# A transformer tower's front: class tile first, two projection banks, split weight quantisation, the rotation's addition on GpSimd

### Which function is being tuned?

```python
x = layernorm(x, ln1_g, ln1_b)                    # 768 numbers per patch
x = jnp.einsum('bhwp,pd->bhwd', x, W) + bias
x = layernorm(x, ln2_g, ln2_b)
x = x.reshape(b, HP * HP, DIM) + pe[None]
cls_tokens = jnp.broadcast_to(cls_token + cls_pos_embedding, (b, 1, DIM))
h = jnp.concatenate((cls_tokens, x), axis=1)
...
h = h + attn(_layernorm(h), w_qkv, w_proj, q_gain)
...
def ternary_weight(w, g=64):                      # of w_qkv (384 x 256) and of w_proj (256 x 256)
    wb = w.astype(jnp.bfloat16)
    wg = wb.reshape(-1, g)
    scale = jnp.clip(jnp.mean(jnp.abs(wg), axis=-1, keepdims=True), 1e-08)
    q = jnp.clip(jnp.round(wg / scale), -1, 1)
    wq = (q * scale).reshape(w.shape)
    return wb + jax.lax.stop_gradient(wq - wb)
...                                               # q and k: RMS norm per head, then
    return jnp.concatenate((x1 * cos + x2 * sin, x1 * -sin + x2 * cos), axis=-1)
```

### What was edited?

The class tile is projected first (`Z_TILE`), together with patch tile 0 in turn 1; patch tiles 1 to 8 follow in turns 2 to 9, so that the loop has one turn fewer. The projection alternates between two PSUM banks and comes ahead of the previous tile's head turning on TensorE. The rotation's last addition and the product `eps_var` move from VectorE to GpSimd. The ternary quantisation is split into the query-key-value columns, done early, and the output-projection columns, done in turn 9. The sum of the patch weights becomes a VectorE reduction and one matmul instead of six, and their centring stands ahead of the quantisation. GpSimd's addition of the bias row to the position table is cut in three, spread over the first turns.

```diff
-        XT, Y, HT, Z, QK = 0, 2, 3, 4, 5
+        Z_TILE = [NT - 1] + list(range(NT - 1))
+        XT, Y, HT, Z, QK = 0, 2, 3, [4, 6], 5
+        TERN_COLS, TERN_GROUPS = [slice(0, 3 * D), slice(3 * D, 5 * D)], [slice(0, 12), slice(12, 20)]
+        def z_items(i):
+            return [0, 1] if i == 1 else [i] if 2 <= i < NT else []
...
         def h_stats(t):
-                nc.vector.tensor_scalar(var_eps[:, t:t + 1], hst[:, t, 1:2], LN_EPS, None, ALU.add).then_inc(step.sem, step.one())
-                waited()
-                nc.vector.tensor_scalar(eps_var[:, t:t + 1], var_eps[:, t:t + 1], F32_EPS, None, ALU.mult).then_inc(h_var.sem, 1)
+                nc.vector.tensor_scalar(var_eps[:, t:t + 1], hst[:, t, 1:2], LN_EPS, None, ALU.add).then_inc(h_var.sem, 1)
...
         def z_rotated(n):
-                nc.vector.tensor_tensor(qkv_c[u], qkv_c[u], qkv_s[u], ALU.add).then_inc(step.sem, step.one())
...
         def row_scaled(n):
+                dve.wait_ge(rot_added.sem, rot_added.done(n))
...
+            def patch_total():
+                dve.wait_ge(patch_scaled.sem, patch_scaled.done(0))
+                nc.vector.tensor_reduce(patch_t, patch_c.rearrange("p k d -> p d k"), AX.X, ALU.add).then_inc(patch_totaled.sem, 1)
...  VectorE's order
+            patch_total()
             x_stats(0)
-            ternary_rounded()
             patch_weights()
-            x_stats(1)
-            for i in range(NT + 2):
-                if 0 <= i - 2 < NT:
-                    z_rotated(i - 2)
+            ternary_rounded(0)
+            patch_rows()
+            for i in range(NT + 1):
+                if i == 1:
+                    nc.vector.tensor_tensor(h[0:64, NT - 1, :], cls[:, 0, :], cls[:, 1, :], ALU.add).then_inc(cls_made.sem, 1)
+                    dve.wait_ge(cls_made.sem, cls_made.done(0))
+                    h_stats(NT - 1)
+                for n in z_items(i - 1):
+                    z_rotated(n)
+                for n in z_items(i - 1):
+                    row_factor(n)
                 if 1 <= i <= TOK:
                     h_stats(i - 1)
-                if 0 <= i - 2 < NT:
-                    row_scaled(i - 2)
+                for n in z_items(i - 1):
+                    row_scaled(n)
                 if i < TOK:
                     y_stats(i)
                 if i == 0:
-                    ternary_made()
...
+                    ternary_made(0)
+                    x_stats(1)
                 if i == 1:
                     qkv_weights()
                 if i + 2 < TOK:
                     x_stats(i + 2)
+                if i == TOK:
+                    ternary_rounded(1)
+                    ternary_made(1)
...  GpSimd
             def h_rstd(t):
+                nc.gpsimd.tensor_scalar(eps_var[:, t:t + 1], var_eps[:, t:t + 1], F32_EPS, None, ALU.mult)
                 nc.gpsimd.tensor_tensor(rstd[:, t:t + 1], var_eps[:, t:t + 1], minus_half[:, 0:1], ALU.pow).then_inc(h_rs_ready.sem, 1)
+            def rotation_added(n):
+                pool.wait_ge(rotated.sem, rotated.done(n))
+                nc.gpsimd.tensor_tensor(qkv_c[n % 2], qkv_c[n % 2], qkv_s[n % 2], ALU.add).then_inc(rot_added.sem, 1)
...
+            for i in range(NT + 1):
+                for n in z_items(i - 1):
+                    rotation_added(n)
...  TensorE
-            def projected(t):
-                if t >= 1:
-                    pe.wait_ge(rotated.sem, rotated.done(t - 1))
-                    pe.wait_ge(v_half.sem, v_half.done(t - 1))
+            def projected(n):
+                if n >= 2:
+                    pe.wait_ge(rotated.sem, rotated.done(n - 2))
+                    pe.wait_ge(v_half.sem, v_half.done(n - 2))
...
             def patch_sums():
-                for k in range(KP):
-                    mm = nc.tensor.matmul(psum[:, SUM, 0:D], ones, patch_c[:, k, :], start=(k == 0), stop=(k == KP - 1))
+                nc.tensor.matmul(psum[:, SUM, 0:D], ones, patch_t, start=True, stop=True).then_inc(patch_summed.sem, 1)
...
-                if i >= 2:
-                    heads_turned(i - 2)
-                if 1 <= i <= NT:
-                    projected(i - 1)
+                for n in z_items(i):
+                    if n >= 1:
+                        rows_turned(n)
+                    projected(n)
+                for n in z_items(i - 1):
+                    heads_turned(n)
+            ternary_proj_turned()
...  SyncE: the loads of the experts also wait for the last quantised columns
+            sp.wait_ge(tern_ready.sem, tern_ready.done(1))
```

More of the change, by code:

```diff
@@ L418, in h_stats, with z_rotated @@
                 waited()
-                nc.vector.tensor_scalar(var_eps[:, t:t + 1], hst[:, t, 1:2], LN_EPS, None, ALU.add).then_inc(step.sem, step.one())
-                waited()
-                nc.vector.tensor_scalar(eps_var[:, t:t + 1], var_eps[:, t:t + 1], F32_EPS, None, ALU.mult).then_inc(h_var.sem, 1)
-            def z_rotated(t):
-                u = t % 2
-                dve.wait_ge(z_squared.sem, z_squared.done(t))
+                nc.vector.tensor_scalar(var_eps[:, t:t + 1], hst[:, t, 1:2], LN_EPS, None, ALU.add).then_inc(h_var.sem, 1)
+            def z_rotated(n):
+                u, t = n % 2, Z_TILE[n]
+                dve.wait_ge(z_squared.sem, z_squared.done(n))
                 nc.vector.tensor_reduce(qkv_ss[:, u, :], qkv_sq[u].rearrange("p (g c) -> p g c", c=HD), AX.X, ALU.add).then_inc(ss_ready.sem, 1)
-                z = psum[:, Z, 0:ROT].rearrange("p (g c) -> p g c", c=HD)
+                z = psum[:, Z[u], 0:ROT].rearrange("p (g c) -> p g c", c=HD)
                 cc, ss = rot[:, t:t + 1, 0, :], rot[:, t:t + 1, 1, :]
@@ L431, in z_rotated, with row_factor @@
                 nc.vector.tensor_tensor(qkv_s[u][:, :, 8:16], z[:, :, 0:8], ss[:, :, 8:16].to_broadcast((P, HK, 8)), ALU.mult).then_inc(rotated.sem, 1)
-                waited()
-                dve.wait_ge(rotated.sem, rotated.done(t))
-                nc.vector.tensor_tensor(qkv_c[u], qkv_c[u], qkv_s[u], ALU.add).then_inc(step.sem, step.one())
-            def row_scaled(t):
-                u = t % 2
-                dve.wait_ge(sd_ready.sem, sd_ready.done(t))
+            def row_factor(n):
+                u = n % 2
+                dve.wait_ge(sd_ready.sem, sd_ready.done(n))
                 nc.vector.reciprocal(qkv_rg[:, u, :], qkv_sd[:, u, :]).then_inc(step.sem, step.one())
@@ L441, in row_scaled @@
                 nc.vector.tensor_tensor(qkv_rg[:, u, :], qkv_rg[:, u, :], gain[:, :], ALU.mult).then_inc(step.sem, step.one())
+            def row_scaled(n):
+                u = n % 2
                 waited()
-                if t >= 2:
-                    dve.wait_ge(qkT_turned.sem, qkT_turned.done(t - 2))
+                dve.wait_ge(rot_added.sem, rot_added.done(n))
+                if n >= 2:
+                    dve.wait_ge(qkT_turned.sem, qkT_turned.done(n - 2))
                 q_out = qk_row[u][:, 0:HEADS * HD].rearrange("p (b n d) -> p n b d", b=2, n=8)
@@ L451, in row_scaled, with ternary_rounded @@
                 nc.vector.tensor_tensor(k_out, k_in, k_scale, ALU.mult).then_inc(row_made.sem, 1)
-            def ternary_rounded():
-                dve.wait_ge(tern_copied.sem, tern_copied.done(0))
-                nc.vector.tensor_reduce(tern_sum[:, :], groups(tern_b), AX.X, ALU.add, apply_absolute_value=True).then_inc(step.sem, step.one())
+            def ternary_rounded(part):
+                c, g = TERN_COLS[part], TERN_GROUPS[part]
+                dve.wait_ge(tern_copied.sem, tern_copied.done(part))
+                nc.vector.tensor_reduce(tern_sum[:, g], groups(tern_b[:, c]), AX.X, ALU.add, apply_absolute_value=True).then_inc(step.sem, step.one())
@@ L456, in ternary_rounded @@
                 waited()
-                nc.vector.tensor_scalar(tern_scale[:, :], tern_sum[:, :], 1.0 / 64.0, 1.001172e-08, ALU.mult, ALU.max).then_inc(step.sem, step.one())
+                nc.vector.tensor_scalar(tern_scale[:, g], tern_sum[:, g], 1.0 / 64.0, 1.001172e-08, ALU.mult, ALU.max).then_inc(step.sem, step.one())
                 waited()
-                nc.vector.reciprocal(tern_inv[:, :], tern_scale[:, :]).then_inc(step.sem, step.one())
+                nc.vector.reciprocal(tern_inv[:, g], tern_scale[:, g]).then_inc(step.sem, step.one())
@@ L460, in ternary_rounded @@
                 waited()
-                nc.vector.tensor_tensor(groups(tern_v), groups(tern_b), spread(tern_inv[:, :]), ALU.mult).then_inc(step.sem, step.one())
+                nc.vector.tensor_tensor(groups(tern_v[:, c]), groups(tern_b[:, c]), spread(tern_inv[:, g]), ALU.mult).then_inc(step.sem, step.one())
                 waited()
-                nc.vector.tensor_scalar(tern_q, tern_v, 1.0, -1.0, ALU.min, ALU.max).then_inc(step.sem, step.one())
-            def ternary_made():
+                nc.vector.tensor_scalar(tern_q[:, c], tern_v[:, c], 1.0, -1.0, ALU.min, ALU.max).then_inc(step.sem, step.one())
@@ L466, in ternary_made @@
```

(117 more changed lines are left out.)

31 lines of the change are left out of this document (13 added, 18 removed).

### What does the profiler show before the change?

How to read it: one execution, slowest core, us unless ns; L and a number is a source line. 1 busy time by engine, 2 the same in 40 slices (tenths; PEclk the granted TensorE clock), 3 DMA queues, 4 the chain that set the end, 5 groups by cost and what they waited for, 6 DMA issues and landing times.

```text
span 567.8 us, 8905 instructions
## 1 busy us (share of the span) xinstructions
PE 417.8 (74%) x3188; PEld 306.4 (54%) x3189; DVE 324.3 (57%) x877; ACT 248.0 (44%) x515; POOL 141.4 (25%) x167
## 2 busy tenths in 40 slices
PE   4677884467798999999889993352596124699997
PEld 3545662256577886666556781221243013489996
DVE  3858875489844421223321217759898995645642
ACT  4235543246556311222222112495198566285661
POOL 3644443079901240000000064700000000213410
PEclk9969887569989899999999996575556555699999
DMA  8921111295005122111111080000000000000002
GB/s 287 405 103 17 20 15 17 43 420 222 2 1 226 45 101 84 55 38 49 46 31 35 20 305 28 0 1 3 1 1 0 1 2 2 1 1 0 1 20 70
DMA packets 19790, 38.59 MB, mean 68 GB/s; under 512 B 2136, under 2 KB 16164, under 8 KB 18340
## 3 DMA queue, kind: packets, MB, share of 16 engines
q1 hardware_dynamic: 18788, 35.41, 18.1%
q0 software_dynamic: 960, 2.62, 1.3%
HBM read 29.77 MB, written 7.01 MB: 65 GB/s over the span
## 4 chain that ended last, share of the span: by engine, by line
PE 52%; DVE 30%; ACT 8%; issue 6%; POOL 2%; DMA 1%; SPq 0%; DVEq 0%; ACTq 0%
PE psum L1247 10%; PE psum L1254 6%; PE psum L1279 5%; PE psum L2325 4%; PE psum L1293 3%; PE psum L2358 3%; DVE ring L846 2%; DVE att_den L853 2%; PE psum L926 2%; PE psum L610 2%; PE psum L2364 2%; PE psum L1271 1%; DVE att_max L849 1%; ACT experts L1653 1%; PE psum L2342 1%
## 5 line engine op out<-in xcount | busy, mean ns | idle before, releaser
L1247 PE MATMUL psum<-experts,ring 128*128 x136 | 64.3, 596 | 1.9 <-issue 1.2
L1079 DVE TENSOR_TENSOR ring<-ring,psum 128x512 f32<-128x512 f32 x17 | 11.7, 688 | 62.8 <-PE psum L1247 62.8
L1178 POOL DMA_INDIRECT front<-expert_results,slot_of x10 | 9.5, 950 | 125.0 <-DMA expert_results<-ring 122.2
L1254 PE MATMUL psum<-front,shared 128*128 128x256 f32 (+1 forms) x160 | 36.3, 382 | 0.0
L1247 PEld LDWEIGHTS psum<-experts,ring 128*128 128x128 f32 x136 | 23.3, 190 | 19.4 <-issue 19.3
L1254 PEld LDWEIGHTS psum<-front,shared 128*128 128x128 f32 x160 | 30.4, 197 | 3.7
L1279 PE MATMUL psum<-experts,ring 128*128 x136 | 32.1, 379 | 0.0
L1279 PEld LDWEIGHTS psum<-experts,ring 128*128 128x128 f32 x136 | 25.8, 190 | 10.3 <-issue 7.7
L1377 ACT COPY ring<-psum 128x512 f32<-128x512 f32 x17 | 10.0, 586 | 42.3 <-PE psum L1271 42.3
L2325 PE MATMUL psum<-experts 128*128 128x256 f32 (+1 forms) x120 | 27.2, 369 | 0.0
L590 PE MATMUL psum<-experts,ring 128*128 128x256 f32 x108 | 26.0, 392 | 0.8 <-DVE experts L485 0.8
(11 more groups left out here) (363 smaller groups left out, 1087.4 us busy)
## 6 DMA issues: line engine op xcount, KB each, us to landing
experts<-in_experts SPq DMA_DIRECT2D x8, 1536.0 KB, 12.6
experts<-in_x SPq DMA_DIRECT2D x9, 384.0 KB, 8.3
expert_rows<-zeros SPq DMA_DIRECT2D x1, 2176.0 KB, 15.2
ring<-expert_rows SPq DMA_DIRECT2D x17, 128.0 KB, 2.2
shared<-in_shared SPq DMA_DIRECT2D x1, 1536.0 KB, 18.0
experts<-in_ffn_q SPq DMA_DIRECT2D x1, 1536.0 KB, 7.1
experts<-in_ffn_s SPq DMA_DIRECT2D x1, 1536.0 KB, 11.4
experts<-in_pos_embed SPq DMA_DIRECT2D x1, 1152.0 KB, 9.1
```

Source lines behind the costliest of these rows:

```text
L1079: nc.vector.tensor_tensor(o, o, up_bank(g), ALU.mult).then_inc(hidden_done.sem, 1)
L1247: mm = nc.tensor.matmul(bank, sl_xT[t % 2][:, k, :], slot_w(t, block, k, F), start=(k == 0), stop=(k == KD - 1))
L1254: mm = nc.tensor.matmul(o[:, b, 0:w], shared_w(block, k, (2 * half + b) * P, P), moe_x(c)[:, k, 0:w], start=(k == 0), stop=(k == KD - 1))
```

### How long did it take before?

| What | Value |
|---|---|
| Time, median of 3 | 567.54 us (565.18 to 568.33) |
| Profiled execution | 569.89 us, span in the trace 567.8 us |
| Mean granted TensorE clock | 0.829 |
| Chain that ended last, by engine | PE 52%, DVE 30%, ACT 8%, issue 6%, POOL 2% |
| Busy in 40 to 60 us (of 20.00) | DVE 17.05, PE 14.96, ACT 10.85, POOL 7.82 |
| Busy in 80 to 100 us (of 20.00) | PE 12.02, DVE 10.20, ACT 8.63, POOL 6.79 |
| Busy in 100 to 110 us (of 10.00) | DVE 4.67, PE 4.16, ACT 2.32, POOL 0.00 |

### Faster or slower?

New time over old: 0.9832, so faster.

The kernel after takes 558.24 us (556.89 to 562.19, 10 runs) against 567.9 us (565.18 to 570.94, 10 runs) for the kernel before: ratio 0.9832, 95% interval 0.9803 to 0.9861. It is 9.7 us faster, inside the predicted range (548 to 559 us), but 4.7 us short of the predicted 553.5 us. The profiled execution took 559.64 us.

A forecast was written before the change was run, and what follows sets the result against it. In the first 110 us no engine is full; the tile's loop through VectorE, GpSimd, ScalarE and back sets the pace, VectorE busiest. Savings 2 + 4.2 + 7.8 = 14.0 us take 567.5 to 553.5 us, range 548 to 559.

The forecast's parts named there:

- The opening: Before the steady laps: earlier centring saves 3 us, rounding fewer columns 2.4, two tiles' rotations cost about 3; net 2 us.
- The laps: Six steady laps: moving the 0.49 us addition and 0.15 us epsilon product to GpSimd saves 0.7 us each, 4.2 us.
- The end: Last patch statistics to last head copy: one turn fewer 7.2 us, second bank 3 us, less moved rounding; net 7.8 us.
- The way to slower: GpSimd, in order, becomes the loop's longest member and the moved rounding falls wholly on the tail: about 573 us, chance 0.03.

### Why was the prediction right in direction and 4.7 us too hopeful?

**The main cause of the gain.** The front, everything up to the first attention scores, ends 9.7 us earlier (101.31 instead of 111.04 us); the stages behind it take as long as before (456.5 and 456.8 us). No single part carries the gain; four make it up, counted at the first scores. The largest is the shorter opening, about 3.8 us: with the class tile alone put back to the last place, so that the second turn again carries one tile, the third patch tile's statistics, behind which the steady laps begin, came at 38.85 us against 42.62 us before. The class tile's new place is worth 2.4 us net. It shortens the end of the front, from the last patch tile's statistics to the first scores (16.33 us, and 22.29 us with the class tile last, so 5.96 us), and costs 3.36 us in turn 2. The laps give about 2 us. The last 1.4 us are a shorter end even with the class tile last (22.29 against 23.69 us before); the projection's earlier place on TensorE may be the reason, but no run tested it alone.

**The opening: 2 us forecast, 0.4 us measured.** The forecast was 5.4 us gained, 3 by centring the patch weights ahead of the rounding and 2.4 by rounding only three fifths of the columns there, and 3 us lost to a second tile in the second turn; that leaves 2.4 us, which the prediction put down as 2. The loss was sized well (3.4 us). The gain was too high: 3.8 us. The first statistics came 2.4 us earlier rather than 3. Both parts are real: with the centring put back behind the rounding the first scores came 5.1 us later (562.55 us in all), and with the output-projection columns rounded early again 2.7 us later (561.79 us). The two overlap and are not to be added, and of the 5.1 us about 2.5 are TensorE's lower clock in the first projection (5.38 instead of 2.86 us), which the kernel before did not have there. What else the forecast missed is not shown by a run of its own, but the traces show GpSimd's addition to the position table, cut in three, in the chain of the opening (one part, 1.77 us, in the kernel after, and all three, 5.3 us, with the class tile last; none in the kernel before), and VectorE's addition for the class tile at 1.40 instead of 0.41 us beside one of these parts.

**The laps: 4.2 us forecast, 2.0 us measured. This is the step that failed.** The prediction took 0.7 us a lap from moving the rotation's 0.49 us addition and a 0.15 us product to GpSimd, "which has idle time": it counted the time as taken off VectorE and put what the moved addition does to its neighbours on VectorE at nothing. A lap, from one tile's statistics to the next, went from 7.35 to 7.10 us only. VectorE's next instruction but one, a product of 20 columns with both inputs in SBUF, met the 0.86 us addition on GpSimd and lasted until that had ended: 0.75 us instead of 0.18 us. That returns 0.57 us for the 0.49 us that left. With the addition back on VectorE the steady lap was still 7.10 us, so the move saved nothing in the laps; the first scores came 2.3 us later in that run, through the opening and the end, where 1.71 us for the addition itself and 1.13 instead of 0.17 us for a step of the rounding are again meetings with GpSimd. With the product moved behind the row statistics, so that the two no longer met, the product took 0.18 us, the lap 6.69 us, and the kernel 556.38 us (ratio 0.9766 to the kernel before, against 0.9832; the intervals overlap, the first scores at 97.49 instead of 101.31 us are clear). The statistics, with one SBUF input, ran beside the addition at 0.43 us, unhindered. The 0.25 us that the lap did gain is about what two small VectorE operations and a wait had taken (in the timeline before, the epsilon product starts 0.19 us after the operation that it waits for, and the negated mean takes 0.07 us to the next start); that was not run alone. A further 0.6 us came from the last lap, and this was luck, since the prediction did not count it: the lap took 7.98 us before, with TensorE at a granted clock of 0.66 in 79 to 84 us and its projection, 2.77 instead of 1.46 us, in the chain; after, at a clock of 1.00 there, it took 7.10 us like the others.

The Trainium skill, page "SBUF — State Buffer", section "Who interferes with whom", states that a VectorE instruction with two SBUF inputs contends with a GpSimd instruction that reads SBUF, and calls their shared port pair an exclusive lock. The trace agrees: the product, begun second, took 0.75 instead of 0.18 us, and the two ended 0.03 us apart.

**The end: 7.8 us forecast, 7.4 us measured, by parts that were not all right.** The missing turn was put at 7.2 us and measured 5.96 us. The second bank was to let the last projection start 3 us earlier; with one bank the end took 16.34 us against 16.33 us, so it is worth nothing there. The rotation has read the bank before the next projection is due (in the kernel after, at 89.86 us against 90.77 us for the last one). The bank is worth 2.3 us in turn 1 alone, where two projections follow each other. The rounding of the output-projection columns was to cost some 3 us partly hidden, 2.4 us in the sum; it costs 0.2 us (the end took 16.14 us without it), since during its 4.1 us TensorE finishes the last projection (2.93 us) and ScalarE copies the previous tile's heads. That the total came out near is partly luck: the 3 us that the bank did not give were made up by the rounding and by the 1.4 us whose cause is open.

**The way to slower** that the prediction named, GpSimd taken in order becoming the loop's longest member, did not come in the laps: GpSimd is busy 11.51 of 20 us in 40 to 60 us, and the harm in the laps came through the meeting of two instructions, not through GpSimd's queue. In the opening the chain does run through GpSimd's queue, over its addition to the position table.

**The chances.** The gain is clear of the noise, but at 1.7% it is smaller than 2%; if "same" means less than 2% either way, the prediction gave this outcome 0.04. Its own upper bound, 559 us, was a gain of only 1.5%, so 0.93 for "faster" was too sure.

### What carries over to other kernels?

Before an operation is moved from VectorE to GpSimd, look at which VectorE instructions will run beside it: one with both inputs in SBUF was held here until the GpSimd instruction ended, and reordering two independent steps can be worth more than the move (3.8 us at the first scores here). Compare the durations of the same line before and after, since a one-input step was held as well in one run. An extra pipeline turn was dearest in the serial tail (6.0 us at the end, 3.4 us in the second turn), and work that nothing waits for until the next stage was well placed beside that tail (0.2 us there, 2.9 us in the opening). A second buffer is worth something only at the places where the trace shows a wait for the first.

### What did the runs show of the hardware?

The hold-up between VectorE and GpSimd goes both ways and looks like a longer instruction, not like idle time. VectorE's 0.49 us addition took 1.71 us beside GpSimd's 1.81 us one; GpSimd's one-column epsilon product, beside VectorE's row scaling with two SBUF inputs, took 0.38 us, and 0.23 us where they did not overlap. Nor is it only two-input instructions: a one-input VectorE step of the rounding (128x8, float32 to bfloat16) took 1.13 us beside GpSimd's memsets and 0.17 us elsewhere, while the row statistics, also with one input, ran beside GpSimd's addition in their usual 0.43 us. Which property of the step makes the difference was not tested.

TensorE's clock made a 2.7 us delay cost 5.1 us. With the patch weights centred behind the rounding, TensorE stood idle for 2.70 us before the first projection, which then took 5.38 us against 2.86 us at a granted clock of 1.00; the clock was 1.00 up to 15 us, fell while TensorE was idle, and was 0.50 from 16 to 22 us. In the kernel before, whose weight sums are 24 matmuls, it had been idle for 0.79 us at the same place and kept the full clock.
